# Batch 0's first products taken in fp32 from the loads, with a warm-up that waits for less and a re-laid list of steps

### What is the reference?

```python
text, ip = ctx[:, :77], ctx[:, 77:]                   # 77 text and 298 image tokens
q = x @ Wq; k_text = text @ Wk; v_text = text @ Wv    # text keys
ip_k = ip @ Wk_ip; ip_v = ip @ Wv_ip                  # image keys
scores = einsum(q_h, ip_k_h) * scale
text_probs = softmax(q @ k_text.T * scale)
q_sem = text_probs @ text
sem = (q_sem @ ip.T) * scale                          # = text_probs @ (text @ ip.T) * scale
ip_probs = softmax(scores + 0.5 * sem) * spatial_mask
out = (text_out + ip_probs @ ip_v_h) @ Wout + bout + x
```

### What was edited?

The text-by-image product, the text keys and the image key blocks 0 and 1 of batch 0 are computed in fp32 directly from the loaded context and the staged weights. Block 2 stays a product of three. The staging tiles of the first two weights are free for their next loads only when these products are done, and the load of batch 1 waits for them too. The warm-up has six products and waits for two memsets ahead of them, for the others behind. The list is re-laid: gram stands ahead of kt, tp follows v.0.1, and many entries of the later batches have moved. All splits are still made, since batches 1 to 3 use them. Of the list only the first lines are shown.

```diff
-0.qs.0.0 0.ctx.0.0 0.ctx.0.1 0.weight.0 0.ctx.0.2 0.warm.0 0.weight.1 0.kt.0 0.weight.2 0.k.0.0 0.k.0.1 0.weight.3 0.qs.0.1
-0.k.0.2 0.qs.0.2 0.ks.0.0 0.weight.4 0.q.0 0.v.0.0 0.ks.0.1 0.gram.0 0.v.0.1 0.tp.0 0.begin.v.0.2 0.load.13 0.tpn.0 0.tpT.0
-0.v.0.2 0.ks.0.2 0.sem.0 0.max.0.0 0.qs.0.3 0.max.0.1 0.max.0.8 0.ks.0.3 0.semT.0 0.weight.5 0.begin.k.1.0 0.aux.1 0.load.12
...
+0.ks.0.0 0.warm.0 0.ctx.0.0 0.ctx.0.1 0.weight.0 0.qs.0.0 0.qs.0.1 0.ks.0.1 0.ctx.0.2 0.weight.1 0.gram.0 0.kt.0 0.weight.2 0.k.0.0 0.k.0.1 0.weight.3
+0.qs.0.3 0.k.0.2 0.qs.0.2 0.q.0 0.weight.4 0.load.13 0.v.0.0 0.v.0.1 0.tp.0 0.residual.0 0.begin.v.0.2 0.tpn.0 0.tpT.0 0.v.0.2 0.sem.0 0.max.0.0
+0.max.0.1 0.begin.k.1.0 0.ks.0.2 0.max.0.8 0.max.0.9 0.ks.0.3 0.max.0.2 0.weight.5 0.semT.0 0.begin.v.0.3 0.max.0.3 0.max.0.10 0.max.0.11 0.k.1.0
...
@@ -338,9 +330,12 @@
                    pv[0][:, :], pv[1][:, :]]
         ZEROED = len(cleared) + 1
         MASK_STEPS = 8
-        WARM = 5
+        WARM = 6
         LATE = 5
+        FIRST = 2
         CTX_PIECES = [slice(IP0, TP), slice(0, IP0 // 2), slice(IP0 // 2, IP0)]
@@ -441,6 +436,9 @@
                         sp.wait_ge(weight_lo_done, user + 1)
                     else:
                         sp.wait_ge(late_lo_done, user - 2 * LATE + 1)
+                    if user < 2 * FIRST:
+                        sp.wait_ge(*filled(0, *((("kt", 0), ("k", 0, KC - 2))[user // 2])))
                 w, h = LOADS[n]
                 sp.dma_start(stage[stage_of(n)], weights[WEIGHTS[w]][:, h * KH:(h + 1) * KH, :]).then_inc(weight_loaded[n], 16)
@@ -512,6 +510,10 @@
                     sp.wait_ge(ctx_lo_done, len(CTX_PIECES) * b)
                     sp.wait_ge(*freed(b - 1, "q", 0))
+                    if b == 1:
+                        sp.wait_ge(*filled(0, "gram", 0))
+                        sp.wait_ge(*filled(0, "k", 0, KC - 2))
                     load(b)
                     load_x(b)
                 elif kind == "mT":
@@ -1034,11 +1036,27 @@
                     last = nc.tensor.transpose(dst, src, identf[0:n, 0:n])
                 last.then_inc(full(b, *step), 1)
+            def whole_product(dst, w, pair):
+                for n in (2 * w, 2 * w + 1):
+                    pe.wait_ge(weight_loaded[n], 16)
+                    for k in range(KH):
+                        last = nc.tensor.matmul(dst, *pair(stage[stage_of(n)][:, k, :], ctx_in[:, n % 2 * KH + k, :]),
+                                                start=(n % 2 == 0 and k == 0), stop=(n % 2 == 1 and k == KH - 1))
+                return last
             def keys(b, lay, m, half=None):
-                if lay == 0 and m == 0:
-
-                    if b == 0:
-                        pe.wait_ge(const_loaded, 16)
+                if b == 0 and lay == 0 and m < KC - 1:
+                    t = claim(b, "k", lay, m)
+                    whole_product(t[:, 0:IP0], 1, lambda w, c: (w[:, m * P:m * P + P], c[:, 0:IP0]))
+                    pe.wait_ge(const_loaded, 16)
+                    evacuated(b, "kt", 0)
+                    nc.tensor.transpose(t[0:P, IP0:TP], text_k[:, m * P:m * P + P], identf[0:TP - IP0, 0:TP - IP0])\
+                        .then_inc(full(b, "k", lay, m), 1)
+                    return
+                if lay == 0 and m == (KC - 1 if b == 0 else 0):
                     pe.wait_ge(ctx_lo_done, len(CTX_PIECES) * (b + 1))
                 a, e, name = ((0, IP0, "k_ip0"), (IP1, TP, "k_text1"))[lay]
@@ -1063,9 +1081,15 @@
             def text_keys(b):
+                t = claim(b, "kt", 0)
+                if b == 0:
+                    pe.wait_ge(ctx_loaded, 16)
+                    whole_product(t[0:TP - IP0, 0:C], 0, lambda w, c: (c[:, IP0:TP], w)).then_inc(full(b, "kt", 0), 1)
+                    return
                 pe.wait_ge(ctx_lo_done, len(CTX_PIECES) * b + 1)
-                weight_split(b, "k_text0")
-                t = claim(b, "kt", 0)
+                if b == 1:
+                    weight_split(0, "k_text0")
                 a = slice(0, C)
                 product(t[0:TP - IP0, 0:C], [term for k in range(KD) for term in parts(
                     ctx_hi[:, k, IP0:TP], ctx_lo[:, k, IP0:TP], weight(w_hi, "k_text0", k, a), weight(w_lo, "k_text0", k, a))])\
@@ -1112,8 +1136,14 @@
             def text_by_image(b):
+                t = claim(b, "gram", 0)
+                if b == 0:
+                    pe.wait_ge(ctx_loaded, 16)
+                    product(t[0:TP - IP0, 0:IP0], [(ctx_in[:, k, IP0:TP], ctx_in[:, k, 0:IP0]) for k in range(KD)])\
+                        .then_inc(full(b, "gram", 0), 1)
+                    return
                 pe.wait_ge(ctx_lo_done, len(CTX_PIECES) * (b + 1))
-                t = claim(b, "gram", 0)
                 product(t[0:TP - IP0, 0:IP0], [term for k in range(KD) for term in parts(
                     ctx_hi[:, k, IP0:TP], ctx_lo[:, k, IP0:TP], ctx_hi[:, k, 0:IP0], ctx_lo[:, k, 0:IP0])]).then_inc(full(b, "gram", 0), 1)
@@ -1218,9 +1248,10 @@
                 if kind == "warm":
                     pe.wait_ge(rows_zeroed, 1)
-                    pe.wait_ge(zeroed, ZEROED)
+                    pe.wait_ge(ring_free[SLOTS - 1], 1)
                     for n in range(WARM):
                         nc.tensor.matmul(ps[SLOTS - 1][0:S, 0:KC * S], rowT[:, 0, :], rowT[:, :, :], start=True, stop=True)
+                    pe.wait_ge(zeroed, ZEROED)
                 elif kind == "xT":
                     evacuated(b, "out", 0)
                     if b == B - 1:
```

More of the change, by code:

```diff
@@ L51 @@
 ORDER = """
-0.qs.0.0 0.ctx.0.0 0.ctx.0.1 0.weight.0 0.ctx.0.2 0.warm.0 0.weight.1 0.kt.0 0.weight.2 0.k.0.0 0.k.0.1 0.weight.3 0.qs.0.1
-0.k.0.2 0.qs.0.2 0.ks.0.0 0.weight.4 0.q.0 0.v.0.0 0.ks.0.1 0.gram.0 0.v.0.1 0.tp.0 0.begin.v.0.2 0.load.13 0.tpn.0 0.tpT.0
-0.v.0.2 0.ks.0.2 0.sem.0 0.max.0.0 0.qs.0.3 0.max.0.1 0.max.0.8 0.ks.0.3 0.semT.0 0.weight.5 0.begin.k.1.0 0.aux.1 0.load.12
-0.max.0.9 0.max.0.2 0.begin.v.0.3 0.max.0.3 0.max.0.10 0.max.0.11 0.k.1.0 0.max.0.4 0.begin.k.1.1 0.max.0.5 0.max.0.6 0.v.0.3
@@ new lines @@
+0.qs.0.3 0.k.0.2 0.qs.0.2 0.q.0 0.weight.4 0.load.13 0.v.0.0 0.v.0.1 0.tp.0 0.residual.0 0.begin.v.0.2 0.tpn.0 0.tpT.0 0.v.0.2 0.sem.0 0.max.0.0
+0.max.0.1 0.begin.k.1.0 0.ks.0.2 0.max.0.8 0.max.0.9 0.ks.0.3 0.max.0.2 0.weight.5 0.semT.0 0.begin.v.0.3 0.max.0.3 0.max.0.10 0.max.0.11 0.k.1.0
+0.load.12 0.aux.0 0.max.0.4 0.aux.1 0.v.0.3 0.max.0.5 0.max.0.6 0.begin.k.1.1 0.max.0.7 0.k.1.1 0.mT.0.0 0.max.0.16 0.max.0.17 0.begin.v.1.0
+0.weight.6 0.max.0.18 0.begin.v.1.1 0.max.0.19 0.max.0.12 0.ip.1 0.v.1.0 0.max.0.13 0.ones.0 0.v.1.1 0.max.0.14 0.load.14 0.load.15 0.max.0.15
@@ new lines @@
+0.exp.0.0.0 0.exp.0.0.1 0.wq.1 1.next 0.v.1.2 0.exp.0.0.2 0.mT.0.1 0.weight.7 0.wo.0 0.masks.0 0.ipk.1 0.exp.0.1.0 0.exp.0.1.1 0.pv.0.0 0.exp.0.1.2
+0.exp.0.2.0 0.exp.0.2.1 0.ks.1.0 0.exp.0.2.2 0.pv.0.1 0.exp.0.3.0 0.exp.0.3.1 0.exp.0.3.2 0.pv.0.2 0.ks.1.3 0.exp.0.4.0 0.kip 0.exp.0.4.1 0.ks.1.1
+0.exp.0.4.2 0.pv.0.3 1.ctx.0.0 0.mask.1 1.ctx.0.1 0.ipkT.1 0.pv.0.4 0.oT.0.0 0.oT.0.1 1.kt.0 0.oT.0.2 1.ctx.0.2 0.ipv.1 0.hsT.0 1.v.0.0 0.out.0 1.q.0
+0.ks.1.2 1.qs.0.1 0.xT.1 1.k.0.0 0.q.1 1.k.0.1 1.k.0.2 1.v.0.1 0.max.1.0 0.extra 1.tp.0 0.max.1.8 1.gram.0 1.tpn.0 0.max.1.2 1.begin.v.0.2 0.max.1.10
@@ new lines @@
+0.masked 0.qs.1.1 0.qs.1.0 1.tpT.0 0.max.1.4 1.v.0.2 0.max.1.6 1.qs.0.0 1.begin.v.0.3 1.sem.0 0.max.1.16 0.max.1.18 0.qs.1.2 0.mT.1.0 1.begin.k.1.1
+1.v.0.3 0.max.1.12 0.max.1.14 1.begin.k.1.0 1.k.1.0 0.mT.1.1 1.max.0.0 1.k.1.1 0.exp.1.0.0 1.max.0.1 0.qs.1.3 0.exp.1.0.1 1.max.0.8 1.max.0.9
+0.exp.1.0.2 1.qs.0.2 0.exp.1.1.0 1.max.0.2 0.exp.1.1.1 1.max.0.3 0.pv.1.0 1.max.0.10 1.max.0.11 0.exp.1.1.2 1.qs.0.3 0.exp.1.2.0 1.max.0.4 0.exp.1.2.1
+1.max.0.5 1.ks.0.1 0.exp.1.2.2 0.pv.1.1 1.max.0.6 1.max.0.7 0.exp.1.3.0 1.semT.0 0.exp.1.3.1 1.max.0.16 1.max.0.17 0.exp.1.3.2 1.mT.0.0 0.pv.1.2
@@ new lines @@
+1.max.0.18 1.ks.0.0 0.exp.1.4.0 1.max.0.19 2.next 0.exp.1.4.1 1.max.0.12 1.ks.1.0 0.pv.1.3 1.masked 1.max.0.13 0.exp.1.4.2 1.max.0.14 1.max.0.15
+1.exp.0.0.0 1.exp.0.0.1 1.exp.0.0.2 1.extra 0.pv.1.4 1.mT.0.1 1.v.1.0 1.exp.0.1.0 1.exp.0.1.1 1.exp.0.1.2 0.oT.1.0 0.oT.1.1 0.oT.1.2 1.exp.0.2.0
+1.ks.1.3 1.pv.0.0 1.pv.0.1 1.begin.v.1.1 1.exp.0.2.1 1.exp.0.2.2 1.exp.0.3.0 1.ks.0.2 0.hsT.1 1.v.1.1 2.qs.0.0 1.exp.0.3.1 1.exp.0.3.2 1.ks.1.2
+1.exp.0.4.0 1.pv.0.2 1.ks.1.1 1.ks.0.3 1.exp.0.4.1 1.exp.0.4.2 0.out.1 1.pv.0.3 1.pv.0.4 1.oT.0.0 1.oT.0.1 0.store.1 1.oT.0.2 1.kip 2.q.0 1.hsT.0
@@ new lines @@
+1.residual.0 1.qs.1.1 1.v.1.2 2.ctx.0.0 2.ctx.0.1 2.ctx.0.2 1.out.0 2.kt.0 1.xT.1 2.k.0.0 2.qs.0.1 1.q.1 2.k.0.1 2.k.0.2 2.ks.0.1 2.v.0.0 2.tp.0
+1.max.1.0 1.max.1.8 2.tpn.0 2.gram.0 1.max.1.2 1.max.1.10 1.qs.1.0 2.tpT.0 1.qs.1.3 2.begin.v.0.1 1.max.1.4 2.sem.0 1.max.1.6 2.v.0.1 1.max.1.16
+2.begin.v.0.2 2.qs.0.2 1.max.1.18 2.v.0.2 1.max.1.12 2.ks.0.3 1.qs.1.2 1.mT.1.0 1.max.1.14 2.begin.k.1.0 2.k.1.0 1.mT.1.1 2.max.0.0 2.begin.k.1.1
```

(20 more changed lines are left out.)

### What did one profiled run look like?

How to read it: one execution, slowest core, us unless ns; L and a number is a source line. 1 busy time by engine, 2 the same in 40 slices (tenths; PEclk the granted TensorE clock), 3 DMA queues, 4 the chain that set the end, 5 groups by cost and what they waited for, 6 DMA issues and landing times.

```text
span 296.6 us, 7263 instructions; the slowest of 8 cores (290.0 to 296.6 us)
## 1 busy us (share of the span) xinstructions
PE 276.8 (93%) x2842; PEld 245.3 (83%) x2842; DVE 185.4 (63%) x573; ACT 137.7 (46%) x311; POOL 60.4 (20%) x109
## 2 busy tenths in 40 slices
PE   5599899889979999999999999999999999799997
PEld 3499698678969988988999989898988987586875
DVE  2854487862436778866268787843588976118833
ACT  2355443971411276755222576743222268244760
POOL 0808152400076000000075000000490000060000
PEclk9799999999987999999999999999999999999999
DMA  6997765338556010743357102724582003550001
GB/s 165 292 261 184 196 108 179 130 65 231 128 121 178 21 30 6 205 107 87 69 120 178 40 4 63 190 83 110 122 205 55 4 4 74 131 122 11 5 2 41
DMA packets 22052, 32.10 MB, mean 108 GB/s; under 512 B 5596, under 2 KB 17338, under 8 KB 22011
## 3 DMA queue, kind: packets, MB, share of 16 engines
...
q10 hardware_dynamic: 1024, 1.15, 1.4%
...
## 4 chain that ended last, share of the span: by engine, by line
PE 79%; DVE 8%; ACT 6%; DMA 3%; issue 3%; DVEq 0%
PE ring_banks L1024 45%; PE outputs_pair L1177 9%; PE ring_banks L1154 8%; PE ring_banks L1138 7%; PE ring_banks L1034 5%; DVE row_max L810 3%; ACT prob L617 3%; DMA ctx_in<-in_ctxT_dram 2%; PE outputs_pair L1138 2%; PE ring_banks L1285 2%; DMA q_st<-max_rows 1%; DVE ctx_lo L773 1%; DVE prob L827 1%; DVE k_lo L780 1%; PE ring_banks L1267 1%
## 5 line engine op out<-in xcount | busy, mean ns | idle before, releaser
L1024 PE MATMUL ring_banks<-w_hi,ctx_hi 128*125 128x320 f32 (+1 forms) x128 | 42.2, 329 | 3.4 <-issue 3.4
L1154 PE MATMUL ring_banks<-q_st,k_st 103*125 103x224 f32 x240 | 42.3, 289 | 1.3 <-ACT mask_rows L695 0.5
L1138 PE MATMUL ring_banks<-k_st,q_st 96*112 96x376 f32 (+1 forms) x130 | 38.1, 358 | 4.6 <-issue 4.0
L1024 PE MATMUL ring_banks<-w_lo,ctx_hi 128*125 128x320 f32 (+1 forms) x128 | 40.4, 315 | 0.0
L1024 PE MATMUL ring_banks<-w_hi,ctx_lo 128*125 128x320 f32 (+1 forms) x128 | 40.1, 314 | 0.0
L1154 PEld LDWEIGHTS ring_banks<-q_st,k_st 103*125 103x125 f32 x240 | 33.8, 187 | 6.6 <-issue 3.4
L827 DVE TENSOR_TENSOR prob<-ring_banks,semT 125x448 f32<-125x448 f32 x60 | 34.3, 619 | 7.5 <-PE ring_banks L1154 6.2
L1177 PE MATMUL outputs_pair<-prob,val 125*17 125x112 f32 x1280 | 37.0, 260 | 0.5 <-ACT prob L617 0.3
L617 ACT ACTIVATE prob<-prob 125x448 f32<-125x448 f32 x60 | 32.7, 579 | 10.3 <-DVE prob L827 10.2
L815 DVE CUSTOM_DVE_ANT_0 ring_banks<-ring_banks,sem_f 112x298 f32<-112x298 f32 x80 | 37.3, 466 | 0.0
L623 ACT ACTIVATE prob<-ring_banks 125x448 f32<-125x448 f32 x60 | 29.4, 546 | 9.6 <-PE ring_banks L1154 9.0
...
## 6 DMA issues: line engine op xcount, KB each, us to landing
...
```

The source lines that it names most:

```text
L1024: last = nc.tensor.matmul(dst, *terms[t], start=(t == 0), stop=(t == n - 1))
L1138: last = nc.tensor.matmul(t[0:S, 0:TP], q_st[place][0:rows, p, r * S:r * S + S], k_st[place][0:rows, p, :], start=True, stop=True)
L1154: last = nc.tensor.matmul(t[0:CT, r * PAIR_W:r * PAIR_W + PAIR_W], k_st[place][0:K_EXP, p, c * CT:c * CT + CT], q_st[place][0:K_EXP, p, :] ...
```

### What were the times without the change?

| what | value |
|---|---|
| median of 3 runs | 299.02 us (298.16 to 299.05) |
| profiled execution, span of the slowest core | 296.6 us |
| spans of the eight cores | 290.0 to 296.6 us |
| TensorE matmul busy | 276.8 us, 93% |
| VectorE, ScalarE, GpSimd busy | 185.4, 137.7, 60.4 us |
| DMA share in 5-10, 10-15, 15-20 us | 0.98, 0.97, 1.02 |
| granted TensorE clock in 5-10, 10-15, 15-20 us | 1.00, 0.66, 1.00 |

### What was predicted before the run?

TensorE was taken to bound the kernel once it runs, the change acting on its first 30 us of waiting for loads and splits. A 2.5 us gain at the text scores, nearly all kept, gave 299.0 - 2.5 = 296.5 us, range 294.6 to 298.9.

### What happened to the run time?

The kernel now needs 0.93% more time.

| | before | after |
|---|---|---|
| median of 10 runs each | 298.59 us (296.78 to 300.07) | 302.41 us (299.26 to 313.26) |
| ratio after to before | | 1.0093, 95% interval 1.0049 to 1.0137 |
| profiled execution, time and span of the slowest core | span 296.6 us | time 303.79 us, span 302.0 us |
| spans of the eight cores | 290.0 to 296.6 us | 293.6 to 302.0 us |

The change makes the kernel slower by 0.9%, about 2.8 us. Some executions of either kernel run longer with part of the cores at a lower clock, the profiled one of after among them, and the ratios leave these out. Times inside the kernel are medians over the eight cores of one profiled execution, or rows of one core.

What follows compares the result with a forecast made beforehand.

Steps and rivals of the forecast that it cites:

- The products after the warm-up ran at about half rate: First 30 us, kernel before: first product starts at 11.82 us; 24 matmuls take 4.99 us where 12 take 1.69 later.
- The warm-up can start near 1.5 us and text by image near 7: Front of the kernel: warm-up needs only the first memsets, ends about when the context lands; text-by-image follows at 7 us.
- Four fp32 products of 298 columns take 2.04 us: Text-by-image on TensorE: 0.51 us per fp32 product, four in 2.04 us, against 1.69 for the twelve split ones.
- the three such products and the text keys add about 1.5 us of TensorE: Front of the kernel: added cost of three such fp32 products and the text keys, about 1.5 us more of TensorE.
- The loads stop TensorE ahead of the image values: After the queries, near 19.3 us: second half weight lands near 20.5, split near 22.0; value products start near 22.0, not 22.5.
- The idle time there: Ahead of the image values: TensorE idles 2.7 us, named within the strongest way to the other side.
- 2.5 us gained at the text scores: At the text scores: 2.5 us expected, with value products starting sooner and text-by-image (1.69 us) no longer behind them.
- Nearly all of it at the end: Text scores to the end: maxima, exponentials and full TensorE stretch hang on each other, so nearly all 2.5 us stays.
- The strongest way to the other side: Idling before image values, half rate (1.5 us lost), later weight loads, worse list fit in later batches: 300.0 us; slower 0.10.
- The later loads: Weight loads held until the image keys are done push back the second layer's values; no size of its own.

### Why was the prediction wrong?

The forecast was 296.5 us, 2.5 us less than before. Measured were 302.41 us against 298.59 in runs taken side by side, a ratio of 1.0093 (1.0049 to 1.0137). It was wrong in its sign, and by one step.

**The main cause.** In batch 0 the first layer's maxima read keys and queries that transfers stack into place first, and after the change these transfers, all but the first quarter, land hardly sooner or later: the second quarter of the query stack at 34.6 us instead of 35.0, the last at 40.4 instead of 38.9 (medians of the eight cores). The first maximum starts 2.6 us sooner, at 31.0 instead of 33.5; then TensorE finds the stacks unfinished, idles 2.2 to 4.3 us for the first two quarters and on six cores 0.9 to 2.5 us more for the last, and its granted clock falls from 1.00 to 0.74 to 0.91 over 30 to 50 us. With what the re-laid list changed in the order of transfers, this costs 5.2 us between the first and the last of these maxima, which ends at 52.0 us instead of 49.4.

**Shown by undoing it.** With the third and fourth quarter of the query stack issued in the old order, the last maximum ended at 50.4 us and the ratio was 1.0037 (0.9991 to 1.0083). With two mask row transfers held until the query stack had landed, the last quarter landed at 36.6 us instead of 40.4 and the last maximum again ended at 50.4. With both and dummy products in TensorE's waits, the clock stayed at 1.00 over 30 to 50 us on six of eight cores and it ended at 48.1. With the old list of steps under the new products, which takes away both the lead and the changed transfers, the ratio was 1.0000 (0.9960 to 1.0040). And with the old quarter order and 2.7 us of dummy work ahead of the text scores, which takes the change's lead away again and keeps the later batches as re-laid, the kernel ran at 1.0007 (0.9970 to 1.0044), with the clock at 1.00 on all cores over 30 to 50 us and the last maximum at 48.6. Delaying TensorE by 2.7 us cost nothing. Over the five kernels with new products and re-laid list that have a ratio, the time follows the end of the last maximum: 48.6, 50.4, 50.9, 52.0 and 52.9 us go with 1.0007, 1.0037, 1.0059, 1.0093 and 1.0177.

Point by point:

- *The products after the warm-up ran at about half rate, 24 matmuls in 4.99 us where 12 take 1.69.* Per matmul that is 1.5 times as long, not twice: the granted clock was at its half from about 11.5 to 14.9 us, and at 1.00 for the rest of that stretch.
- *The warm-up can start near 1.5 us and text by image near 7.* Right: 1.46 and 6.91 us.
- *Four fp32 products of 298 columns take 2.04 us.* Right: 2.01 us. That the three such products and the text keys add about 1.5 us of TensorE did not matter: with the fp32 products and the old list the ratio was 1.0000 (0.9960 to 1.0040).
- *The loads stop TensorE ahead of the image values, whose second half weight lands near 20.5 us.* Right in kind; it landed at 19.6 us (median, 18.2 to 21.4). The idle time there was forecast at 2.7 us and was 0 to 3.2; only one core fell to the half clock there.
- *2.5 us gained at the text scores.* It was more: they end at 25.9 us instead of 29.4, and 2.6 us of these 3.5 were left at the first maximum.
- *Nearly all of it at the end, since the maxima, the exponentials and the rest hang on each other.* This is the step that failed. The maxima hang on the stacks as well, a wait that the forecast had left out. The trace before had said so: on core 1 TensorE waits 0.51 us at 33.36 us for the second quarter, which lands at 33.8, so the slack there was nil. A lead of 2.5 us in front of a transfer that lands when it did can only turn into idle time, and of 5.2 us lost there the forecast had none.
- *The strongest way to the other side*, 300.0 us, named a half rate from idling ahead of the image values, later weight loads and a worse fit of the re-laid list in the later batches. The mechanism, idle time followed by the half rate, was right; it struck behind the text scores and not ahead of the values. The later loads were not it: with the new products and holds on the old list nothing was lost.

The Trainium skill, "TensorE: Matmul & The Clock Gate", section "HAM oscillation — how this bites in real kernels", describes a kernel whose TensorE idles at DMA waits and therefore runs part of its time at the lower clock. This trace agrees in kind: behind waits of 1.8 and 2.3 us on one core, six products take 1.76 us that take 1.00 in the kernel before, where no wait of that core in that stretch is over 0.6 us.

**What the transfers did to each other.** Two transfers of mask rows go out on GpSimd's queue and the query quarters on SyncE's. Issued at 33.2 us, the former keep the last quarter from landing until 40.4; held until it has landed, they let it land at 36.6. They are dear for their size: on core 1 after the change, 32 to 40 us, GpSimd's queue (q0) moved 0.24 MB in 35.5% of the DMA engines' time, and SyncE's (q1) 0.46 MB in 24.2% (packets, MB, share):

```profile
q0 software_dynamic: 179, 0.24, 35.5%
q1 hardware_dynamic: 563, 0.46, 24.2%
```

The Trainium skill, "DMA: Bandwidth & Descriptors", section "Queues, rings and completion order", says that each DMA engine takes turns between the queues that have work for it. The runs are in line with that: with work on both, each queue took its share, and the quarter landed 3.8 us later for it.

**What stays open.** How the 5.2 us divide is not measured. Each of the two order terms gave 1.6 us at the last maximum, alone, and all three changes together 3.9 us; but these are medians of one execution each, where two kernels of equal time (before, and the old list with the new products) differ by 0.9 us. The low clock has no run of its own: dummies in the waits without the rest lost time, 1.0177 and 1.0059, since they cost TensorE time of their own and left the wait for the last quarter, and the run with the text scores held back also moved the mask rows from 33.2 to 36.3 us. What the trace after shows is that the cores with 10.2 us at half clock take 23.5 and 23.9 us from first to last maximum, and those with 3.4 us 19.8 to 19.9, against 15.9 before; with 6.8 us it is 18.8 to 23.0.

A third transfer moved in the list, and no run took that back by itself. The load of the residual rows of x, issued by ScalarE at 24.9 to 29.0 us after and at 40.3 to 43.2 before, now stands among the stacking transfers, where the DMA engines are busy for 0.85 to 0.99 of the time (24 to 32 us; 0.73 to 0.97 before). On core 1 (KB, us to landing):

```profile
x_mid<-in_x_dram ACTq DMA_DIRECT2D x1, 140.0 KB, 6.3
```

At the 217 GB/s that core 1 moves in these 8 us it is about 0.7 us of transfer, an estimate. It may be part of why the second quarter, issued 2.2 us sooner, lands only 0.3 us sooner.

The re-laid list also has two waits of TensorE in the later batches that the old list does not have, and no run took them away by themselves: one of 0.8 to 1.9 us at 102 to 113 us on nearly all cores, in front of a maximum of the second batch, and one of 1.6 to 2.0 us at 261 to 278 us on every core, for a query stack. From the last maximum to the end, after takes 245.5 us (median of the cores), before 243.3, and the old list with the new products, whose time is that of before, 246.1. So no loss of the later batches can be read off, but one of a microsecond or two is not excluded. It may be why the kernel with the text scores held back, 0.8 us ahead of the kernel before at the last maximum, was not ahead at the end.
